# A graph network's first SAGE layer: both products move into the edge sort, the sum starts from the own product

## The diff under test

The sort loop also transposes each normalised group and multiplies it with both first-layer weights, and stores two products instead of `h`. The own product is started from the bias. Both sums now run in `graph_pass`: the first gathers the neighbour products, seeds PSUM with the own product times the degree (at least 1), and applies the relu as it divides by the degree; the second starts from zeros and divides by the degree. The first `sage_pass`, `sum_over_nodes` and what the step plan prepared for it are gone, and the second `sage_pass` reads means that are already scaled.

```diff
@@ order_edges, ScalarE
-                with act.Fori(0, GROUPS // 2) as it:
+                def copy_turned(g, half):
+                    act.wait_ge(h_turned, g + 1)
+                    act.copy(hb_t[:, half], bank(k, 4)).then_inc(h_turn_copied, 1)
+
+                def seed_bias():
+                    act.copy(bank(k, 6), k.b["b0"][:, :, :]).then_inc(bias_seeded, 1)
+
+                def take_parts(g, half, stored):
+                    act.wait_ge(parts_done, g + 1)
+                    act.wait_ge(parts_stored[half], stored)
+                    for n in range(2):
+                        ins_ = act.copy(parts_out[:, half, n], bank(k, 5 + n))
+                    ins_.then_inc(parts_made, 1)
+
+                def group(g, half, lap):
+                    for b in range(DEPTH):
+                        if b == 2 and (lap is not None or half == 1):
+                            if lap is not None:
+                                take_parts(g - 2, half, (lap - 1) * 32)
+                            act.wait_ge(parts_made, g - 1)
+                            seed_bias()
+                        weigh(g, b)
+                    if lap is not None or half == 1:
+                        copy_turned(g - 1, 1 - half)
+                    normalise(g, half)
+
+                act.activation(warm[:, :], k.eps[:, :], ACT.Sqrt)
...
@@ order_edges, TensorE
+                def turn_nodes(g, half):
+                    pe.wait_ge(h_made, g + 1)
+                    if not isinstance(g, int) or g:
+                        pe.wait_ge(h_turn_copied, g)
+                    for n in range(GT):
+                        mm = pe.transpose(bank(k, 4)[:, n, :], hb[:, half, n, :], k.ident[:, :])
+                    mm.then_inc(h_turned, 1)
+
+                def multiply_nodes(g, half):
+                    pe.wait_ge(h_turn_copied, g + 1)
+                    pe.wait_ge(bias_seeded, g + 1)
+                    for n in range(GT):
+                        for p in range(2):
+                            mm = pe.matmul(bank(k, 5 + p)[:, n, :], hb_t[:, half, n, :], k.w_first[:, p, :],
+                                           start=p == 0, stop=True, skip_group_check=True)
+                    mm.then_inc(parts_done, 1)
+
+                def tiles_of(g, half, first):
                     for b in range(DEPTH):
-                        tile(it * DEPTH + b, b, False)
+                        tile(g * DEPTH + b, b, first and half == 0)
+                        if first and half == 0:
+                            continue
+                        if b == 0:
+                            turn_nodes(g - 1, 1 - half)
+                        if b == 2:
+                            multiply_nodes(g - 1, 1 - half)
...
@@ graph_pass, ScalarE
+                if own_scale is None:
+                    act.copy(k.ps[:, first:first + GT, 0:D], seed[:, r] if own else seed[:, :, :]
+                             ).then_inc(seeded.sem, 1)
+                    return
+                for q in range(GT):
+                    ins = act.activation(k.ps[:, first + q, 0:D], seed[:, r, q, :], ACT.Copy,
+                                         scale=own_scale[:, bass.ds((lap * UNROLL + n) * GT + q, 1)])
+                ins.then_inc(seeded.sem, 1)
...
@@ node_pass, loads
-                    by = tile_rows if table is k.agg else rows
-                    sp.dma_start(buf[:, t.r, :, 0:c], by(table, t.g * GT, GT)[:, :, 0:c]
+                    sp.dma_start(buf[:, t.r, :, 0:c], rows(table, t.g * GT, GT)[:, :, 0:c]
@@ sage_pass, ScalarE
-            def means(t):
-                b = t.b
-                landed(act, t)
-
-                act.wait_ge(s.h_t.sem, t.free)
-                for q in range(GT):
-                    ins = act.activation(mean[:, b, q, :], ab[:, t.r, q, :], ACT.Copy,
-                                         scale=k.mean_scale[:, bass.ds(t.g * GT + q, 1)])
-                ins.then_inc(s.part_ready.sem, 1)
...
@@ build
-            lambda: prepare(k, ins, t0),
-            lambda: sum_over_nodes(k, t0, k.agg),
-            lambda: sage_pass(k, t0, w["self0"], w["neigh0"], b["b0"], t1),
-            lambda: sum_over_nodes(k, t1, k.agg),
+            lambda: prepare(k, ins, t0, r0),
+            lambda: graph_pass(k, t0, t1, k.mean_scale, own_table=r0, own_scale=k.in_degree),
+            lambda: graph_pass(k, t1, k.agg, k.mean_scale, own=False),
             lambda: sage_pass(k, t1, w["self1"], w["neigh1"], b["b1"], t0, ins["x"], r0),
```

More of the change, by code:

```diff
@@ L29 @@
 RING = 7
-SPARE = 16
 HALF = 4
@@ L159, in rows @@
     return ap.rearrange("(p t) d -> p t d", p=P)[:, bass.ds(first, tiles), :]
-def tile_rows(ap, first, tiles):
-    return ap[bass.ds(first * P, tiles * P), :].rearrange("(t p) d -> p t d", p=P)
 def setup(k, ctx):
@@ L183, in setup @@
     k.w = {n: sb("w_" + n, [P, P]) for n in
-           ("self0", "neigh0", "self1", "neigh1", "ni", "nj", "ea", "q", "k", "u", "gcn", "g0", "g1", "g2")}
+           ("self1", "neigh1", "ni", "nj", "ea", "q", "k", "u", "gcn", "g0", "g1", "g2")}
+    k.w_first = sb("w_first", [P, 2, P])
     k.wf_diff = sb("wf_diff", [P, P])
@@ L195, in setup @@
     k.rel = {o: sb("rel_" + o, [P, STEPS + SPT]) for o in ("dst", "src")}
-    k.keep = {o: sb("keep_" + o, [P, STEPS + SPT]) for o in ("dst",)}
     k.weight = sb("weight_dst", [P, STEPS + SPT])
@@ L201, in setup @@
     k.edge_dst = sb("edge_dst", [P, TILES + SLOTS], I32)
-    k.ctl_slot = {o: sb("ctl_slot_" + o, [1, STEPS], I32) for o in ("dst",)}
-    k.ctl_out = {o: sb("ctl_out_" + o, [1, 2, STEPS // 2], I32) for o in ("dst",)}
-    k.ctl_ready = {o: sb("ctl_ready_" + o, [1, STEPS // REGION], I32) for o in ("dst",)}
     k.ctl_free = {o: sb("ctl_free_" + o, [1, GROUPS], I32) for o in ("dst", "src")}
@@ L212, in setup @@
     k.mean_scale = sb("mean_scale", [P, TILES])
+    k.in_degree = sb("in_degree", [P, TILES])
     k.dinv_w = sb("dinv_w", [P, TILES])
@@ L217, in setup @@
     k.table = [dram(f"table{n}", [NP, D]) for n in range(2)]
-    k.agg = dram("agg", [NP + SPARE * P, D])
+    k.agg = dram("agg", [NP, D])
     k.z = dram("z", [NP, ZW])
@@ L245, in constants_and_loads @@
     wf = ins["L1_gnn_Wf"]
-    loads = [(k.w["self0"][:, :], ins["L0_gnn_W_self0"]), (k.w["neigh0"][:, :], ins["L0_gnn_W_neigh0"]),
+    loads = [(k.w_first[:, 0, :], ins["L0_gnn_W_neigh0"]), (k.w_first[:, 1, :], ins["L0_gnn_W_self0"]),
              (k.w["self1"][:, :], ins["L0_gnn_W_self1"]), (k.w["neigh1"][:, :], ins["L0_gnn_W_neigh1"]),
@@ L318, in _, with prepare @@
             dve.tensor_tensor(k.w["nj"][:, :], k.w["nj"][:, :], k.wf_diff[:, :], ALU.subtract)
-def prepare(k, ins, normed):
+def prepare(k, ins, neighbour, own):
     with ExitStack() as ctx:
@@ L325, in prepare, with order_edges @@
                   for o in ("src", "dst")}
-        order_edges(k, ins, starts, normed)
+        order_edges(k, ins, starts, neighbour, own)
         for n, o in enumerate(("dst", "src")):
             plan_steps(k, n, o, starts[o])
-def order_edges(k, ins, starts, normed):
+def order_edges(k, ins, starts, neighbour, own):
     nc, s = k.nc, k.s
@@ L372, in order_edges @@
         root, rstd, shift = (sb(n, [P, 2, GT]) for n in ("x_root", "x_rstd", "x_shift"))
-        x_landed, h_stored = ([sem(f"{name}{n}") for n in range(2)] for name in ("x_landed", "h_stored"))
+        hb_t = sb("h_first_t", [P, 2, GT, P])
+        parts_out = sb("first_parts", [P, 2, 2, GT, D])
+        warm = sb("root_warm", [P, 1])
+        x_landed, parts_stored = ([sem(f"{name}{n}") for n in range(2)] for name in ("x_landed", "parts_stored"))
         stats_ready, mv_ready, x_root_ready, rstd_ready, shift_ready, h_made = (sem(n) for n in (
             "x_stats_ready", "x_mv_ready", "x_root_ready", "x_rstd_ready", "x_shift_ready", "h_made"))
+        own_opened = sem("own_opened")
+        h_turned, h_turn_copied, bias_seeded, parts_done, parts_made = (sem(n) for n in (
+            "h_turned", "h_turn_copied", "bias_seeded", "parts_done", "parts_made"))
         ea_in = ins["edge_attr_70"].rearrange("(p t) c -> p t c", p=P)
@@ L552, in _ @@
                 c.mark(dve.tensor_scalar(k.mean_scale[:, :], deg_ps[0], 1.0, None, ALU.max))
+                dve.tensor_scalar(k.in_degree[:, :], deg_ps[0], 1.0, None, ALU.max)
                 c.mark(dve.tensor_scalar(k.dinv_w[:, :], deg_ps[1], 1.0, None, ALU.add))
@@ L573, in weigh, with normalise @@
                                        scale=ew_part[part][:, bass.ds(t, 1)]).then_inc(weighted_ready.sem, 1)
-                with act.Fori(0, GROUPS // 2) as it:
-                    for half in range(2):
[L577 to L588, removed]
+                def normalise(g, half):
+                    act.wait_ge(mv_ready, g + 1)
+                    act.activation(root[:, half, :], mv[:, half, :, 1], ACT.Sqrt, bias=k.eps[:, 0:1]
+                                   ).then_inc(x_root_ready, 1)
+                    act.wait_ge(shift_ready, g + 1)
```

(125 more changed lines are left out.)

142 lines of the change are left out of this document (removed).

## The computation

```python
def _sage_layer(h, src, dst, W_self, W_neigh, b):
    msgs = jnp.take(h, src, axis=0)
    agg = jax.ops.segment_sum(msgs, dst, num_segments=N_NODES)
    deg = jax.ops.segment_sum(jnp.ones((src.shape[0],), h.dtype), dst, num_segments=N_NODES)
    h_neigh = agg / jnp.maximum(deg, 1.0)[:, None]
    return h @ W_self + h_neigh @ W_neigh + b

h = jnp.maximum(_layernorm(x, axis=-1), 0.0)
y = _sage_layer(h, src, dst, W_self0, W_neigh0, b0)
y = jax.nn.relu(y)
y = _sage_layer(y, src, dst, W_self1, W_neigh1, b1)
x = x + y
```

## Baseline

| what | value |
|---|---|
| time before, median of 3 (lowest to highest) | 7804.65 us (7804.23 to 7806.59) |
| the profiled execution: time, span | 7785.19 us, 7783.6 us |
| mean granted TensorE clock of the span | 0.8 |
| busy share PE, DVE, ACT, POOL | 66%, 61%, 45%, 61% |
| DMA, mean | 157 GB/s |

### Its profile

How to read it: one execution, slowest core, us unless ns; L and a number is a source line. 1 busy time by engine, 2 the same in 40 slices (tenths; PEclk the granted TensorE clock), 3 DMA queues, 4 the chain that set the end, 5 groups by cost and what they waited for, 6 DMA issues and landing times. The chain is left out here.

```text
span 7783.6 us, 161431 instructions
## 1 busy us (share of the span) xinstructions
PE 5113.3 (66%) x26904; PEld 3919.8 (50%) x26905; DVE 4743.0 (61%) x16746; ACT 3527.1 (45%) x9746; POOL 4732.5 (61%) x5243
## 2 busy tenths in 40 slices
PE   5777763668766676888886676567644466566565
PEld 2333322558755565555555566554133355555555
DVE  7888885775477785334333498345888644444444
ACT  2666650005500485222234476334577655555333
POOL 3777762772377324777751122775488777777777
PEclk9888876779978898889889899778755577777667
DMA  1222224558655895333334498456645444444566
GB/s 48 79 78 80 77 78 118 156 158 248 207 154 158 252 337 173 94 93 93 94 98 138 155 323 281 145 160 197 216 170 173 141 145 154 135 154 151 170 202 193
DMA packets 911456, 1220.96 MB, mean 157 GB/s; under 512 B 201617, under 2 KB 518612, under 8 KB 911334
## 3 DMA queue, kind: packets, MB, share of 16 engines
q1 hardware_dynamic: 597542, 699.95, 28.4%
q0 software_dynamic: 196288, 453.49, 19.1%
q10 hardware_dynamic: 117504, 66.35, 2.9%
HBM read 715.24 MB, written 504.56 MB: 157 GB/s over the span
## 5 line engine op out<-in xcount | busy, mean ns | idle before, releaser
L1338 POOL DMA_INDIRECT ring<-table,staged x1568 | 1557.0, 993 | 476.1 <-issue 400.9
L1414 PE MATMUL ps<-ring,hot 128*128 x6272 | 1244.1, 372 | 824.0 <-DVE hot L1377 616.8
L1414 PEld LDWEIGHTS ps<-ring,hot 128*128 128x128 f32 x6272 | 1120.6, 273 | 947.9 <-issue 945.5
L1377 DVE TENSOR_TENSOR hot<-iota,rel_dst 128x512 f32<-128x512 f32 x588 | 406.4, 691 | 826.4 <-POOLq L1318 651.3
L1114 POOL DMA_INDIRECT ring<-table,staged x784 | 749.9, 956 | 238.4 <-issue 198.8
L1173 PE MATMUL ps<-ring,hot 128*128 x3136 | 607.7, 362 | 433.4 <-POOLq L1094 299.6
L1173 PEld LDWEIGHTS ps<-ring,hot 128*128 128x128 f32 x3136 | 541.0, 258 | 500.4 <-issue 498.2
L1797 POOL DMA_DIRECT2D table<-out x294 | 158.8, 540 | 895.2 <-ACT out L2033 339.2
L1154 DVE SCALAR_TENSOR_TENSOR acc<-acc,keep_now,ps 128x128 f32<-128x128 f32 x1568 | 535.2, 341 | 238.0 <-PE ps L1173 230.2
L670 POOL DMA_INDIRECT rec_src<-staged_src,place x392 | 377.8, 964 | 231.1 <-issue 130.7
L1198 ACT COPY rel_now<-rel_dst 128x8 f32 (+1 forms) x200 | 39.5, 197 | 1020.3 <-DVE acc L1154 952.4
(11 more groups left out here) (407 smaller groups left out, 12947.1 us busy)
## 6 DMA issues: line engine op xcount, KB each, us to landing
seed<-table SPq DMA_DIRECT2D x392, 256.0 KB
h<-table SPq DMA_DIRECT2D x294, 256.0 KB
table<-out POOLq DMA_DIRECT2D x294, 256.0 KB
agg<-acc SPq DMA_DIRECT2D x784, 64.0 KB
agg<-acc ACTq DMA_DIRECT2D x784, 64.0 KB
agg<-agg SPq DMA_DIRECT2D x196, 256.0 KB
residual<-y POOLq DMA_DIRECT2D x196, 256.0 KB
x<-residual SPq DMA_DIRECT2D x196, 256.0 KB
```

The costliest lines, as they stand in the source:

```text
L1338: pool.indirect_dma_start(ring[:, q * D:(q + 1) * D], None, table, bass.IndirectOffsetOnAxis(ap=staged[:, b, q:q + 1], axis=0)).then_inc(k ...
L1377: ins = dve.tensor_tensor(hot[:, q:q + HALF, :], k.iota[:, :].unsqueeze(1).to_broadcast([P, HALF, P]), k.rel[o][:, bass.ds(step + q, HALF) ...
L1414: pe.matmul(flat[:, bass.ds(banks[q], D)], hot[:, region * REGION + q, :], ring[:, bass.ds(slots[q], D)], start=False, stop=True, skip_gro ...
```

## Expected

The prediction took GpSimd's transfers to pace the sort loop and sums before, and an order wait from ScalarE's copy to pace the new loop. Terms -290 - 40 - 10 + 20 + 250 = -70 us gave 7735 us, range 7620 to 7850.

## On the chip

About level: a run takes 0.19% more time than it did.

The kernel after takes 7819.37 us (median of 20 runs, 7804.96 to 7827.59), the kernel before in the same series 7804.34 us (20 runs, 7796.06 to 7815.44). The ratio is 1.0019 with a 95% interval of 1.0012 to 1.0025: slower by 0.19%, some 15 us. The profiled execution took 7815.56 us, with a span of 7814.0 us and a mean clock of 0.795.

The account below looks back on a forecast made before the run.

Parts of the forecast that it names:

- What paces the kernel: Sort loop and both sum passes: GpSimd's scatters and gathers set the pace, 10.7 us per group and 494 us per sum pass.
- The removed first-layer pass: First layer's own pass, removed: 70 groups in 200 us, so 98 groups take 280 us, 290 with fill; -290 us.
- The second layer's pass: Second layer's pass, bound by transfers: sums read in 2 KB pieces instead of 512 bytes, no scaling on ScalarE; -40 us.
- The shorter step plan: Step plan: being shorter, it gives 10 us.
- The sort loop: Sort loop: products wait for ScalarE's late copy ahead of the last tile's ranks; 2.5 us per group, 98 groups, +250 us.
- the allowance of 0.4 us for slow clock: Sort loop's period: 12.7 us per group, taken as about 13.1 with some slow clock.
- the strongest way to a slower kernel: Sort loop: products meet the lower clock in most groups, period 14.5 us, kernel about 7870 us; chance of slower 0.21.
- The baseline: Sort loop before the change: 777 issues in 1040 us, about 97 groups of 10.7 us.
- The general sum pass: Both sums, run in the general pass: may cost 20 us more in all, by its extra loads.
- The sum: Whole kernel: -290 - 40 - 10 + 20 + 250 = -70 us, chance of faster 0.72.

## Looking back

### Why the prediction was wrong

The main cause of the outcome is the place of the eight products in TensorE's program. They stand ahead of the fourth tile's ranks and wait there for a copy that ScalarE makes last, so a group of the sort loop takes 13.54 us in the mean where it took 10.45. That is 303 us for 98 groups, and it uses up the 299 us that the removed pass had cost. With the products moved behind the fourth tile, and nothing else changed, the kernel takes 7500.85 us, 0.962 of the time before, and the sort loop 10.42 us per group.

- **What paces the kernel: right.** GpSimd's indirect transfers set the pace of the sort loop and of both sums before the change; the sort loop returns to them as soon as the order lets it.
- **The removed first-layer pass, forecast at -290 us: right,** -298.7 us.
- **The second layer's pass, -40 us: right in size,** -37.4 us. It was and is bound by transfers, and the sums that it reads now come in larger pieces: 366 GB/s in place of 334. ScalarE no longer scales these sums either, and no run separates the two.
- **The shorter step plan, -10 us: about right,** -6.4 us.
- **The sort loop, +250 us: the mechanism right, the size too small,** +303.1 us. The chain from ScalarE's normalising through the late copy to the ranks was forecast at 12.7 us with the full clock; a round that met it took 12.54. What failed is the allowance of 0.4 us for slow clock. The products were taken as 1.8 us long and took 296.2 / 98 = 3.02 us in the mean: 2.05 us in 28 groups, 2.95 to 3.63 us in the 70 that met the lower clock. With four of the eight products left out, TensorE's products took 1.65 us less per group and the period fell by 1.51 us, so nearly their whole length stood on the path. That the products would meet the lower clock in most groups was named as the strongest way to a slower kernel, with a period of 14.5 us. It is what happened in those 70 groups: 14.0 us pass in the mean from such products to the next group's, 12.5 us from short ones, and the mean of the loop is 13.54. The baseline was a little high as well: read as 10.7 us from a window that begins 24 us before the first scatter, and used as 10.6, where the loop took 10.45.
- **The general sum pass, +20 us in all, put down to its extra loads: wrong in cause and too small,** +50.8 us. Both sums now run in the pass of the later layers. Its gathers take 1022 ns in the mean where the old pass had 956, and 784 x 66 ns are 52 us. The extra loads aren't the reason: with VectorE's one-hot matrices made by operations of one tensor input, the loads untouched, the gathers took 960 ns, the two sums 48.6 us less, and the kernel 7757.48 us, 0.9948 of the time before where the change has 1.0019. VectorE's operation with two SBUF inputs holds up GpSimd's gathers.
- **The sum.** -70 us was the difference of large terms of both signs, and two of the terms that cost time, the sort loop and the general sum pass, were 53 and 31 us short. Together these 84 us are nearly all of the 85 between -70 and +15, so the direction came out on the other side.

On the clock: the mean granted clock of the sort loop rose with the change, from 0.84 to 0.91 (1.00 is 2.4 GHz, 0.50 is 1.2 GHz), and yet the products met the lower level in 70 of 98 groups. They came right after TensorE's wait of some 2.2 us for ScalarE's copy. The wait alone doesn't decide it: in the trace, after 2.27 us one group's products took 3.55 us, and after 2.15 us another's took 2.05. With the products behind the fourth tile the wait was gone, the products took 1.96 us per group and the loop's clock was 0.99. The Trainium skill, page "TensorE: Matmul & The Clock Gate", section "HAM oscillation — how this bites in real kernels", describes bursts of products that each start at half rate after a wait, there a longer one for transfers. The trace agrees in those 70 groups, and not in the other 28.

### What to carry to other kernels

When work is moved into a loop that another engine paces, its amount is the lesser question: walk once around the loop, through every engine's program in order, and look for an instruction whose input comes late and which stands ahead of one that another engine needs early. Here one number in the program, the tile behind which the products stand, was worth 311 us, four per cent of the kernel. And price a stretch of TensorE that follows a wait at both clocks, with the slower one as the likely case (here it was met in 70 groups of 98), above all where the forecast is a small difference of large terms.

### What the runs showed of the hardware that was not expected

VectorE's operation with two SBUF inputs lengthens the GpSimd gathers that begin while it runs: from 0.95 us up to 1.47 us in the two sums, and from 956 to 1022 ns in the mean of all. Of 186 such gathers 170 end 0.82 to 0.84 us after the operation does; the other 16, which begin in its first or last moments, take 0.95 us. The 598 gathers that begin at another time take 0.95 us in the mean, those among them that are under way when the operation begins too.

A second input alone doesn't do it: in the kernel before, 413 gathers of the two sums begin inside VectorE's accumulation of 0.34 us, which reads one tensor from SBUF and one from PSUM, TensorE's output memory, and they take 0.95 us in the mean.

The kernel before held the sign of it already, in passes that the change doesn't touch: groups of GpSimd's gathers in its weighted graph pass (4800 to 5500 us), where the one-hot matrices come from one-input operations, and in later passes (6200 to 7000 us), where they come from two-input ones and VectorE also adds two SBUF tensors:

```profile
L1338 POOL DMA_INDIRECT ring<-table,staged x392 | 375.4, 958 | 118.9 <-issue 100.6 <-DMA ring<-table,staged 11.3 <-PE ps L1414 7.0
...
L1338 POOL DMA_INDIRECT ring<-table,staged x599 | 601.5, 1004 | 180.9 <-issue 151.9 <-DMA ring<-table,staged 23.8 <-PE ps L1414 5.2
```

958 ns against 1004 ns for the same transfer in the mean. Whether the later passes would gain from the other form as the two sums did was not tried.
